# Layernorm, hierarchical attention and routed experts on one core: attention split six to ten batches instead of eight to eight

## The chip, the cores and the metric

The kernel runs on one core of a Trainium2 chip. A core has a matrix engine (TensorE, PE in the profile; its weight loads are listed as PEld), a vector engine (VectorE, DVE), an activation engine (ScalarE, ACT), GpSimd (POOL) and SyncE (SP), each with an instruction stream of its own, and 16 DMA engines that move data between device memory and the on-chip buffers. The engines wait for each other on semaphores only. The metric is the device time of one execution in microseconds (us). Smaller is better.

## The reference

The input `x` has 16 batches of 512 tokens with 256 features. Everything is float32. Cut to what matters:

```python
xn  = layernorm(x)
out = x + attention(xn) + ffn(xn)

# attention, 16 heads of 16, scale 1/4
q, k = rope(xn Wq'), rope(xn Wk');  v = xn Wv'
k1 = blocks of 32 keys @ k_lod1'           # 16 block keys per head
top 8 per query and head by q . k1, among blocks 0 to 14 and many copies of block 15
attend = picked blocks | last 128 keys, and causal
out = softmax(q k' masked by attend) v, then @ Wo'

# ffn, 8192 tokens, 32 experts, 6 per token
scores = sigmoid(xn Wg');  4 of 8 groups, 6 of the experts in them;  weights normalised, * 2.5
routed = sum over the 6 of weight * (silu(xn gate') * (xn up')) down'
shared = (silu(xn sg') * (xn su')) sd'
ffn = routed + shared
```

## The kernel before

The program has four stages, one after another, with a point where all engines meet between them.

1. `front`: layernorm and routing of all 64 token tiles (a tile is 128 tokens, so a batch is four tiles), the rotated keys and the block keys. Each of a token's six choices gets a slot, that is a row of the sorted list `xs_d`.
2. `attention(..., half=0)`, called **part 0** here: attention and the shared expert for batches 0 to 7. Its result (`part`, the residual included) goes to `part_d`. Beside it, GpSimd alone scatters the normalised rows of **all 16** batches into `xs_d`: `scatter_all` issues 33 indirect DMAs for padding (L1045), then four tiles x six choices for each batch (L1031), and `load_rows` (L1019) fetches the rows of the next batch. At its end GpSimd waits until the last rows have landed; only then can the stage end.
3. `experts`: the weights of the 32 experts are loaded, then 416 tiles of 128 rows are worked off; results go to `y_d`. It needs all rows in `xs_d`.
4. `attention(..., half=1)`, **part 1**: the same attention for batches 8 to 15. Beside it, the six expert rows of each token are gathered and added. `gather(n)` on GpSimd (L1060 to L1067) fetches the six rows of tile `summed[n]`; `add_rows` on VectorE (L1615) adds them with their weights, six dependent instructions a tile. For a tile of part 0 (an *old* tile) the target is `total`, which GpSimd loads from `part_d` (L1064) and writes to `out` (`store`, L1074). For a tile of part 1 (an *own* tile) the target is `part`, to which `output` (L1597) adds the attention later.

A batch is worked in two **units**, an even one (heads 0 to 7) and an odd one (heads 8 to 15), numbered `u = 2b + c` within a part. The order of the work is written out by hand: `stage(u)` of each engine runs `NI` = 20 **steps** `i`, and at a step it does a piece of the row maxima of unit `u + 1` (`score_max` on TensorE, L1172 to L1177, read by `maxima` on VectorE, L1572 and L1578), a piece of the exponentials of unit `u` (`score_exp` on TensorE, L1191 to L1196, read by ScalarE, L1383), and whatever else is assigned to that step. Scores go through four PSUM banks, two for the maxima and two for the exponentials: TensorE can be at most two pieces ahead of VectorE. VectorE's instruction at steps 4, 9, 14 and 19 is the one of L1572, which happens four times in each unit and so marks the steps in the trace.

`ADDS = (4, 12, 13, 18)` are the steps at which VectorE adds a tile in part 1. With eight batches and 64 tiles these are four tiles in every unit: in the even unit of batch `b` the four old tiles of batch `b`, in the odd unit the four own tiles. After step 18 of the even unit VectorE still has to do the shared expert's product of step 19 (L1476, L1480), for which TensorE waits before its query projection (L1105).

GpSimd's order in part 1 is fixed by `combine_all`: `store(n - 2)`, which for an old tile waits until that tile has been added, then `gather(n)`, which waits until tile `n - 3` has been added, since there are three gather buffers (`RG`).

```python
BH = B // 2
        for g in range(BH):
            summed += [(TB * g + q, False) for q in range(TB)] + [(TB * (BH + g) + q, True) for q in range(TB)]
```

Of the kernel before, what the change touches and what calls it, by code (L numbers as in the profile page):

```python
# [17 lines left out]
B, S, D = 16, 512, 256  # L18
T = B * S
NT = T // P  # L20
TB = S // P
# [684 lines left out]
            turns(dve, turn, beside=choice_weights)  # L706


BH = B // 2
RG = 3  # L710
H, HD = 16, 16
HU = 8
# [6 lines left out]
ADDS = (4, 12, 13, 18)  # L719
# [16 lines left out]
def attention(nc, x, xn_d, xs_d, part_d, y_d, out, ks_all, A, K, half):  # L736
# [5 lines left out]
    with ctx:  # L742
        sb = lambda n, s, d: ctx.enter_context(nc.sbuf_tensor(f"{n}_h{half}", s, d))
        ps = lambda n, s, d: ctx.enter_context(nc.psum_tensor(f"{n}_h{half}", s, d))
        sem = lambda n: K.semaphore(ctx, nc, f"{n}_h{half}")
        b0, rows = BH * half, slice(BH * half * S, BH * (half + 1) * S)
        ks_d = ks_all[b0:b0 + BH]


# [96 lines left out]
        s_ad = sem("tile_summed")  # L846
        s_ob = [sem(f"out_stored{j}") for j in range(2)]
# [3 lines left out]

        units = 2 * BH
        in_a = [(n, 0) for n in ("xT0", "xT1", "Q0", "sa0", "sb0", "sT0", "Q1")]
        in_b = []
        for u in range(-1, units):
# [5 lines left out]
            if c == 0:  # L861
                in_a += [("G0", b), ("U0", b), ("G1", b), ("U1", b)]
            if c == 1 and b + 2 < BH:
                in_a += [("xT0", b + 2), ("xT1", b + 2)]
# [8 lines left out]
            if u >= 0:  # L873
                in_b += [(f"o0_{c}", b), (f"o1_{c}", b)]
        in_b += [(n, BH - 1) for n in ("t0", "t1", "y0", "y1")]
        a, bb = Bank(in_a, 2), Bank(in_b, 1)
# [8 lines left out]

        x_v = x[b0:b0 + BH].rearrange("b (t p) n -> b p t n", p=P)
        xn_v = xn_d[rows].rearrange("(b t p) n -> b p t n", t=TB, p=P)
# [2 lines left out]
        part_t = part_d.rearrange("(t p) n -> t p n", p=P)  # L890
        out_t = out.rearrange("b (t p) n -> (b t) p n", p=P)
        summed = []
        for g in range(BH):
            summed += [(TB * g + q, False) for q in range(TB)] + [(TB * (BH + g) + q, True) for q in range(TB)]
        old = [sum(1 for k in range(n) if not summed[k][1]) for n in range(NT + 1)]
        res_v = part_v if half == 0 else out[b0:b0 + BH].rearrange("b (t p) n -> b p t n", p=P)
        block = ctx.enter_context(nc.Block())
# [119 lines left out]
        def _(pool):  # L1017
# [36 lines left out]
            def gather(n):  # L1054
                t, own = summed[n]
                r, u, o = n % RG, n // RG, old[n]
                if u > 0:
                    pool.wait_ge(s_ad, n - RG + 1)
                    pool.sem_inc(s_pass_s, 1)
                nc.gpsimd.tensor_copy(gidx[:, r, :], K.slots[:, t, :]).then_inc(s_gi, 1)  # L1060
                if not own:
                    if o >= 2:
                        pool.wait_ge(s_ob[o % 2], 16 * (o // 2))
                    pool.dma_start(total[:, o % 2, :], part_t[t]).then_inc(s_tl[o % 2], 16)  # L1064
                pool.wait_ge(s_gi, n + 1)
                for k in range(TOPK):
                    nc.gpsimd.indirect_dma_start(yk[:, r, k, :], None, y_d,  # L1067
                                                 bass.IndirectOffsetOnAxis(ap=gidx[:, r, k:k + 1], axis=0)).then_inc(s_gt[r], 16)

            def store(n):  # L1070
                t, own = summed[n]
                if not own:
                    pool.wait_ge(s_ad, n + 1)
                    pool.dma_start(out_t[t], total[:, old[n] % 2, :]).then_inc(s_ob[old[n] % 2], 16)  # L1074

            def combine_all():
                for n in range(NT):
                    if n >= 2:
                        store(n - 2)
                    gather(n)  # L1080
                for n in range(NT - 2, NT):
                    store(n)
                for r in range(2):
                    pool.wait_ge(s_ob[r], 16 * (old[NT] // 2))

            if half == 0:
                scatter_all()
# [344 lines left out]
        def _(dve):  # L1432
# [71 lines left out]
            def block_keys(b, c):  # L1504
                k1 = K.k1[:, c, bass.ds(b0 + b, 1), :]
                nc.vector.tensor_tensor(k1bd[:, :, 0:NB], k1.broadcast_to((P, HU, NB)),
                                        hmask[:, :, None].broadcast_to((P, HU, NB)), ALU.mult).then_inc(s_kb, 1)
                dve.wait_ge(s_kb, 2 * b + c + 1)
                nc.vector.tensor_copy(k1bd[:, :, NB:CAND], k1bd[:, :, NB - 1:NB].broadcast_to((P, HU, CAND - NB))).then_inc(s_k1, 1)
# [58 lines left out]
            def maxima(u, i):  # L1568
                (tiles, heads), j = IT1[i], i % 2
                dve.wait_ge(s_sR[j], FILLS * u + i // 2 + 1)  # L1570
                if len(heads) == 2:
                    ins = nc.vector.tensor_reduce(m[:, heads[0]:heads[0] + 2, 1], psS[:, j, :].rearrange("p (h n) -> p h n", h=2),  # L1572
                                                  AX.X, ALU.max)
                else:
                    at = 0
                    for t in tiles:
                        n = P * (t + 1)
                        ins = nc.vector.tensor_reduce(m[:, heads[0], t:t + 1], psS[:, j, at:at + n], AX.X, ALU.max)  # L1578
                        at += n
                ins.then_inc(s_sF[j], 1)  # L1580
# [11 lines left out]
            def output(b, v):  # L1592
                dve.wait_ge(s_xr, 16 * b + 16)
                if half == 1:
                    dve.wait_ge(s_ad, 2 * TB * (b + 1))
                dve.wait_ge(s_bR, bb.count(f"y{v}", b))
                nc.vector.tensor_tensor(part[:, 2 * v:2 * v + 2, :].rearrange("p t n -> p (t n)"),  # L1597
                                        part[:, 2 * v:2 * v + 2, :].rearrange("p t n -> p (t n)"), psB[:], ALU.add).then_inc(s_bF, 1)
# [30 lines left out]
            def stage(u):  # L1629
                b, c = divmod(u, 2)  # L1630
                exps, maxs, prep = u >= 0, u + 1 < units, u + 2 < units
                even = exps and c == 0
                for i in range(NI):
                    if maxs:
                        maxima(u + 1, i)
                    if i == 1 and exps:
                        max_rows(u, 1)
                    if i < 6 and prep:
                        rotate_part(u + 2, i)
                    if i == 6 and prep:  # L1640
                        block_keys(*divmod(u + 2, 2))
                    if i in (7, 9) and even and b > 0:
                        output(b - 1, (i - 7) // 2)
                    if 8 <= i < 12 and prep:
                        selection_part(u + 2, i - 8)
                    if i == 14 and maxs:
                        max_rows(u + 1, 0)
                    if i in (15, 16) and even:
                        shared(b, 0, i - 15)
                    if i == 17 and exps:  # L1650
                        rows_out(u, 0)
                    if i == 19 and even:
                        for piece in range(2):
                            shared(b, 1, piece)
                    if i in ADDS and exps and half == 1:
                        add_rows(b)
                if exps:
                    rows_out(u, 1)
# [117 lines left out]
```

## Time and profile before

| | |
|---|---|
| device time, median of 3 runs | 2887.14 us (2885.72 to 2894.32) |
| the profiled execution | 2893.51 us, of which the profile spans 2891.9 us |
| busy share of the span | PE 80%, VectorE 61%, GpSimd 39%, ScalarE 34% |
| mean granted TensorE clock | 0.888 of full speed |
| front | 0 to 418.6 us |
| part 0 (8 batches, all scatters) | 418.6 to 1257.8 us, 839.2 us |
| weights and experts | 1257.8 to 1948.7 us, 691.0 us |
| part 1 (8 batches, all gathers and adds) | 1948.7 to 2891.9 us, 943.2 us |

The boundaries are the first instructions of a stage: GpSimd's load of rows at 418.58 us, ScalarE's load of the expert weights at 1257.75 us, SyncE's load of the identity at 1948.73 us. The stages don't overlap, so the program's time is the sum of four, and a stage is as long as the engine that is last in it. The two parts do the same attention; part 1 is 104 us longer.

### The profile page before, as it was taken

How to read it: one execution, taken by the hardware profiler on the slowest of the kernel's cores; microseconds unless marked ns; L12 is line 12 of the kernel's file. 1: busy time of each engine (PE TensorE's matmuls, PEld its weight loads, DVE VectorE, ACT ScalarE, POOL GpSimd, SP SyncE). 2: the span in 40 equal slices, each digit the busy share in tenths (PEclk: the TensorE clock that was granted, in tenths of full speed). 3: DMA queues.
4: the chain of work that ended last, by engine and by line, in shares of the span. 5: the costliest groups of instructions: out<-in, count | busy, mean ns of one | idle time of the engine just before them, and what ended most of it. 6: DMA issues, size and time to landing. Idle time of an engine off the chain costs nothing. (4 is left out here: it accounts for less than half of the span.)

```text
span 2891.9 us, 50878 instructions
## 1 busy us (share of the span) xinstructions
PE 2319.0 (80%) x15937; PEld 1771.1 (61%) x15938; DVE 1754.5 (61%) x5929; ACT 973.2 (34%) x2190; POOL 1126.5 (39%) x1384
## 2 busy tenths in 40 slices
PE   2676636888888888929999999994888887887886
PEld 1455424566656655629999999983555565565564
DVE  5656568756665666404553333337777777777764
ACT  1111102444444444412333333321443343343443
POOL 0000016766666650004443333331436446445444
PEclk9667756999999999969999999995998999998998
DMA  5112146666666664155555555546666666656652
GB/s 149 66 66 88 66 138 176 177 180 182 178 172 178 170 154 80 37 230 161 169 170 171 168 170 170 170 151 137 145 133 136 141 137 139 142 127 138 131 129 77
DMA packets 283103, 411.96 MB, mean 142 GB/s; under 512 B 42234, under 2 KB 201859, under 8 KB 282028
## 3 DMA queue, kind: packets, MB, share of 16 engines
q1 hardware_dynamic: 182094, 223.00, 31.3%
q0 software_dynamic: 43824, 119.60, 15.1%
q10 hardware_dynamic: 57010, 67.19, 6.6%
q8 instruction: 90, 1.47, 0.2%
q14 instruction: 85, 0.70, 0.1%
HBM read 238.39 MB, written 172.43 MB: 142 GB/s over the span
## 5 line engine op out<-in xcount | busy, mean ns | idle before, releaser
L1172 PE MATMUL psS_h<-kst_h,qst_h 128*128 128x512 f32 (+3 forms) x1024 | 437.4, 447 | 86.1 <-DVE m_h L1578 52.0
L648 POOL COPY wtile<-w_gate_up 128x512 f32 x416 | 256.9, 647 | 605.8 <-PE psG L616 384.5
L1578 DVE TENSOR_REDUCE m_h<-psS_h 128x1 f32<-128x512 f32 (+2 forms) x768 | 365.2, 504 | 194.3 <-PE psS_h L1177 182.1
L1031 POOL DMA_INDIRECT xs_d<-xns_h,idx_h x384 | 385.5, 1004 | 205.4 <-issue 112.4
L1067 POOL DMA_INDIRECT yk_h<-y_d,gidx_h x384 | 378.8, 987 | 119.1 <-issue 108.9
L616 PE MATMUL psG<-xT,wtile 128*128 128x128 f32 x3328 | 407.4, 276 | 0.0
L1191 PE MATMUL psS_h<-qst_h,kst_h 128*128 128x512 f32 (+3 forms) x1024 | 397.7, 411 | 3.0 <-ACT p0T_h L1383 1.4
L1383 ACT ACTIVATE p1T_h<-psS_h 128x512 f32<-128x512 f32 x384 | 230.7, 603 | 498.4 <-PE psS_h L1196 496.2
L616 PEld LDWEIGHTS psG<-xT,wtile 128*128 128x128 f32 x3328 | 389.7, 193 | 0.5 <-DVE xT L684 0.4
L1172 PEld LDWEIGHTS psS_h<-kst_h,qst_h 128*128 128x128 f32 x1024 | 217.0, 212 | 127.4 <-DVE m_h L1578 62.4
L690 DVE TENSOR_TENSOR hT<-gate,psG 128x256 f32<-128x256 f32 x208 | 87.7, 421 | 298.1 <-ACT gate L660 298.1
L1383 ACT ACTIVATE p0T_h<-psS_h 128x512 f32<-128x512 f32 x256 | 151.7, 596 | 319.0 <-PE psS_h L1196 316.9
L1356 ACT ACTIVATE diag_h<-const_b_h,spart_h 128x128 bf16<-128x128 bf16 x768 | 236.2, 390 | 0.0
L1177 PE MATMUL psS_h<-const_b_h 128*128 128x128 bf16 x1024 | 233.2, 236 | 0.0
L1196 PE MATMUL psS_h<-const_b_h 128*128 128x128 bf16 x1024 | 225.5, 230 | 0.0
L684 DVE COPY xT<-psX 128x512 f32<-128x512 f32 x208 | 143.4, 689 | 118.0 <-PE psX L605 117.9
L626 PE MATMUL psY<-w_down,hT 128*128 x832 | 214.1, 380 | 0.1
L1191 PEld LDWEIGHTS psS_h<-qst_h,kst_h 128*128 128x128 f32 x1024 | 210.3, 205 | 5.9 <-ACT p1T_h L1383 2.4
L660 ACT ACTIVATE gate<-psG 128x256 f32<-128x256 f32 x208 | 79.9, 384 | 348.4 <-PE psG L616 348.4
L1175 PE MATMUL psS_h<-const_b_h,diag_h 128*128 128x128 bf16 x768 | 186.6, 243 | 0.0
L1194 PE MATMUL psS_h<-diag_h,const_b_h 128*128 128x128 bf16 x768 | 182.9, 238 | 0.0
L1572 DVE TENSOR_REDUCE m_h<-psS_h 128x2 f32<-128x512 f32 x128 | 87.8, 686 | 143.7 <-PE psS_h L1177 143.5
(178 smaller groups left out, 4035.3 us busy)
## 6 DMA issues: line engine op xcount, KB each, us to landing
xrow<-xs_d SPq DMA_DIRECT2D x208, 256.0 KB, 2.7
y_d<-yrow ACTq DMA_DIRECT2D x208, 256.0 KB, 2.1
kst_h<-k_split SPq DMA_DIRECT2D x256, 128.0 KB
qst_h<-q_split SPq DMA_DIRECT2D x256, 128.0 KB
k_split<-ksp SPq DMA_DIRECT2D x64, 256.0 KB
q_split<-split_h SPq DMA_DIRECT2D x64, 256.0 KB, 2.3
xin<-in_x SPq DMA_DIRECT2D x16, 512.0 KB, 6.2
xn_d<-xnorm SPq DMA_DIRECT2D x16, 512.0 KB, 4.6
```

The lines of the kernel that those rows point to most:

```text
L616: ins = nc.tensor.matmul(psG[:, d, m, P * i:P * i + P], wtile[:, (j - 1) % R, i, k, I * m:I * m + I], xT[:, d, i, k, :], start=(k == 0), s ...
L626: ins = nc.tensor.matmul(psY[:, d, D * i:D * i + D], hT[:, d, P * i:P * i + P], w_down[:, bass.ds(e, D)], start=True, stop=True)
L648: nc.gpsimd.tensor_copy(wtile[:, j, i], w_all[:, :, bass.ds(cols["v"][2 * j + i], 2 * I)]).then_inc(s_wt[i], 1)
L1031: nc.gpsimd.indirect_dma_start(xs_d, bass.IndirectOffsetOnAxis(ap=idx[:, c, t, k:k + 1], axis=0), xns[:, c, t, :], None).then_inc(s_sc[c], 16)
L1067: nc.gpsimd.indirect_dma_start(yk[:, r, k, :], None, y_d, bass.IndirectOffsetOnAxis(ap=gidx[:, r, k:k + 1], axis=0)).then_inc(s_gt[r], 16)
L1172: nc.tensor.matmul(psS[:, j, at:at + n], qst[c][:, h, P * t:P * t + P], kst[c][:, h, 0:n], start=True, stop=False)
L1177: ins = nc.tensor.matmul(psS[:, j, at + n - P:at + n], ident_b, caus_qk, start=False, stop=True)
L1191: nc.tensor.matmul(psS[:, j, at:at + n], kst[c][:, h, P * t:P * t + P], qst[c][:, h, P * t:S], start=True, stop=False)
L1196: ins = nc.tensor.matmul(psS[:, j, at:at + P], ident_b, caus_kq, start=False, stop=True)
L1356: ins = nc.scalar.activation(diag[:, c, at, :], ident_b, ACT.Copy, scale=spart[:, c, at:at + 1])
L1383: nc.scalar.activation(out, src, ACT.Exp, scale=float(HD) ** -0.5).then_inc(s_sF[j], 1)
L1578: ins = nc.vector.tensor_reduce(m[:, heads[0], t:t + 1], psS[:, j, at:at + n], AX.X, ALU.max)
```

## The change

`PARTS = (6, 10)` takes the place of `BH = B // 2`: part 0 works on batches 0 to 5, part 1 on batches 6 to 15. There are 24 old tiles now instead of 32, and 40 own ones. The old tiles are dealt out over the ten batches of part 1 by `before`: batches get 2, 2, 3, 2, 3, 2, 2, 3, 2 and 3 of them, always at the first of the steps in `ADDS`, so steps 4 and 12, or 4, 12 and 13, of the even units. Odd units keep their four own tiles. `ends[b]` is the number of tiles that are added when batch `b` of the part is done, and is what `output` waits for. `scatter_all` is unchanged: all 16 batches are scattered beside part 0.

```diff
-BH = B // 2
+PARTS = (6, 10)
...
-        b0, rows = BH * half, slice(BH * half * S, BH * (half + 1) * S)
+        BH, b0 = PARTS[half], sum(PARTS[:half])
+        rows = slice(b0 * S, (b0 + BH) * S)
...
-        for g in range(BH):
-            summed += [(TB * g + q, False) for q in range(TB)] + [(TB * (BH + g) + q, True) for q in range(TB)]
+        before = [TB * PARTS[0] * g // PARTS[1] for g in range(PARTS[1] + 1)]
+        ends = []
+        for g in range(PARTS[1]):
+            summed += [(t, False) for t in range(before[g], before[g + 1])] + [(TB * (PARTS[0] + g) + q, True) for q in range(TB)]
+            ends.append(len(summed))
...
-                    pool.wait_ge(s_ob[r], 16 * (old[NT] // 2))
+                    pool.wait_ge(s_ob[r], 16 * len(range(r, old[NT], 2)))
...
                 if half == 1:
-                    dve.wait_ge(s_ad, 2 * TB * (b + 1))
+                    dve.wait_ge(s_ad, ends[b])
...
-                    if i in ADDS and exps and half == 1:
+                    if i in ADDS and exps and half == 1 and (c == 1 or ADDS.index(i) < before[b + 1] - before[b]):
                         add_rows(b)
```

In the order of the changed kernel every line from `before = ` on stands four lines lower (L1619 for L1615).

VectorE, part 1, even unit of the second batch, from step 17 to the first step of the odd unit. `m_h` are the row maxima, `shT_h` the shared expert, `total_h` an old tile's sum, `on_h` the attention's rows. Before:

```order
1563 L1578 TENSOR_REDUCE m_h<-psS_h 128x1 x2
1564 L1586 RECIPROCAL rs_h<-psB_h 128x16
1565 L1588 TENSOR_TENSOR on_h<-psB_h,rs_h 128x4x64
1566 L1578 TENSOR_REDUCE m_h<-psS_h 128x1 x2
1567 L1615 SCALAR_TENSOR_TENSOR total_h<-yk_h,weights,total_h 128x256 x6
1568 L1572 TENSOR_REDUCE m_h<-psS_h 128x2
1569 L1476 SCALAR_TENSOR_TENSOR shT_h<-shT_h,psA_h 128x512
1570 L1480 SCALAR_TENSOR_TENSOR shT_h<-shT_h,psA_h 128x512
1571 L1586 RECIPROCAL rs_h<-psB_h 128x16
```

The same place in the changed kernel:

```order
1376 L1582 TENSOR_REDUCE m_h<-psS_h 128x1 x2
1377 L1590 RECIPROCAL rs_h<-psB_h 128x16
1378 L1592 TENSOR_TENSOR on_h<-psB_h,rs_h 128x4x64
1379 L1582 TENSOR_REDUCE m_h<-psS_h 128x1 x2
1380 L1576 TENSOR_REDUCE m_h<-psS_h 128x2
1381 L1480 SCALAR_TENSOR_TENSOR shT_h<-shT_h,psA_h 128x512
1382 L1484 SCALAR_TENSOR_TENSOR shT_h<-shT_h,psA_h 128x512
1383 L1590 RECIPROCAL rs_h<-psB_h 128x16
```

The six additions between steps 18 and 19 are gone from this and from every other even unit.

GpSimd, part 1, the end of its stream: `yk_h` are the gathered rows, `out<-total_h` is the store of an old tile, `total_h<-part_d` its load. Before:

```order
284 L1074 DMA out<-total_h 128x256
285 L1060 COPY gidx_h<-slots 128x6
286 L1064 DMA total_h<-part_d 128x256
287 L1067 DMA yk_h<-y_d,gidx_h 128x256 x6
288 L1074 DMA out<-total_h 128x256
289 L1060 COPY gidx_h<-slots 128x6
290 L1067 DMA yk_h<-y_d,gidx_h 128x256 x6
291 L1074 DMA out<-total_h 128x256
292 L1060 COPY gidx_h<-slots 128x6
293 L1067 DMA yk_h<-y_d,gidx_h 128x256 x6
294 L1060 COPY gidx_h<-slots 128x6
295 L1067 DMA yk_h<-y_d,gidx_h 128x256 x6
```

The same place in the changed kernel:

```order
268 L1078 DMA out<-total_h 128x256
269 L1064 COPY gidx_h<-slots 128x6
270 L1068 DMA total_h<-part_d 128x256
271 L1071 DMA yk_h<-y_d,gidx_h 128x256 x6
272 L1078 DMA out<-total_h 128x256
273 L1064 COPY gidx_h<-slots 128x6
274 L1071 DMA yk_h<-y_d,gidx_h 128x256 x6
275 L1078 DMA out<-total_h 128x256
276 L1064 COPY gidx_h<-slots 128x6
277 L1071 DMA yk_h<-y_d,gidx_h 128x256 x6
278 L1064 COPY gidx_h<-slots 128x6
279 L1071 DMA yk_h<-y_d,gidx_h 128x256 x6
```

The rows read alike, but the stores wait for other tiles. Before, the store ahead of the first own gather of the last batch (row 288) waits for the tile that is added at step 13, and the next one (row 291) for the tile of step 18. Now the first (row 272) waits for the tile of step 12 and the next (row 275) for the tile of step 13.

## Rows read from the trace of the kernel before

**Rows 1.** Busy (us, PE, PEld, DVE, ACT, POOL, PEclk, DMA, GB/s): parts 0, 1.

```profile
418.58:1257.75 839.17, 697.13 (x4944) 481.67 (x4944) 522.83 (x2022) 354.14 (x833) 435.38 (x450) 0.91 0.58 150
1948.73:2891.90 943.17, 735.66 (x4944) 507.70 (x4944) 698.40 (x2408) 355.06 (x833) 430.47 (x512) 0.88 0.60 132
```

**Rows 2.** Same view, even units of part 0, from step 4: u=2, u=12.

```profile
593.89:648.56 54.67, 48.30 (x329) 32.64 (x328) 33.10 (x128) 22.71 (x55) 38.38 (x41) 0.94 0.65 177
1085.16:1139.96 54.80, 48.43 (x329) 32.66 (x328) 33.10 (x128) 22.72 (x55) 0.00 (x0) 0.94 0.39 77
```

**Rows 3.** The same view, even units of part 1: u=2 and u=12.

```profile
2139.64:2198.43 58.79, 50.15 (x329) 33.64 (x329) 44.27 (x152) 22.71 (x55) 28.52 (x35) 0.91 0.63 136
2693.34:2749.69 56.35, 48.22 (x329) 32.63 (x329) 44.16 (x153) 22.71 (x55) 27.47 (x34) 0.94 0.61 136
```

**Rows 4.** Same view, odd units: part 0 u=11, part 1 u=1, u=11.

```profile
1040.99:1085.16 44.17, 37.67 (x293) 27.30 (x292) 29.55 (x124) 21.42 (x50) 22.62 (x22) 0.92 0.56 139
...
2087.82:2139.64 51.82, 40.99 (x293) 29.35 (x292) 40.38 (x147) 21.82 (x50) 26.39 (x31) 0.88 0.67 146
2642.28:2693.34 51.06, 39.73 (x293) 28.72 (x292) 40.38 (x147) 21.53 (x50) 24.34 (x28) 0.90 0.61 128
```

**Rows 5.** Even unit u=10 of part 0, from steps 4, 9, 14, 19.

```profile
986.22:1000.53 14.31, 13.71 (x92) 11.56 (x92) 6.83 (x28) 6.00 (x16) 8.47 (x10) 1.00 0.44 147
1000.53:1018.00 17.47, 14.34 (x88) 8.05 (x87) 10.94 (x70) 5.59 (x13) 13.30 (x14) 0.80 0.85 218
1018.00:1027.86 9.86, 9.37 (x62) 6.23 (x62) 6.44 (x14) 5.12 (x13) 7.62 (x8) 1.00 0.40 141
1027.86:1041.00 13.14, 11.00 (x92) 6.81 (x92) 8.90 (x19) 6.01 (x14) 4.19 (x7) 1.00 0.86 161
```

**Rows 6.** Even unit u=10 of part 1 likewise; last: u=12 from step 19.

```profile
2582.47:2596.79 14.32, 13.72 (x92) 11.58 (x92) 9.55 (x35) 6.00 (x16) 5.42 (x7) 1.00 0.24 82
2596.79:2613.97 17.18, 14.04 (x96) 8.37 (x95) 16.40 (x81) 5.83 (x14) 2.72 (x4) 0.90 0.81 166
2613.97:2628.32 14.35, 11.96 (x92) 7.21 (x90) 9.26 (x20) 6.55 (x15) 10.31 (x12) 1.00 0.45 117
2628.32:2642.28 13.96, 10.91 (x53) 6.68 (x54) 8.96 (x19) 4.32 (x11) 10.79 (x14) 0.76 0.91 173
2738.03:2749.69 11.66, 8.49 (x66) 5.42 (x59) 8.88 (x20) 4.92 (x12) 9.06 (x11) 1.00 1.03 173
```

**Rows 7.** The instructions of L1031: duration in ns, first and last start.

```profile
L1031 POOL DMA_INDIRECT xs_d<-xns_h,idx_h x384: 968/972/1962, 464.6 to 1069.1; - x192
```

**Rows 8.** Instructions in order of time where part 0 ends: start, duration, instruction.

```profile
1254.40 0.36 SPq L924 DMA_DIRECT2D part_d<-part_a_h  x1
1257.75 0.40 ACTq L470 DMA_DIRECT2D w_gate_up<-in_gate_upT  x1
```

**Rows 9.** u=14 from step 4 to 19, then to the end: both parts.

```profile
1179.70:1213.97 34.27, 33.17 (x230) 23.14 (x230) 14.58 (x29) 14.46 (x35) 0.00 (x0) 1.00 0.10 32
1213.97:1254.38 40.41, 31.94 (x246) 21.25 (x245) 6.75 (x13) 15.09 (x27) 0.00 (x0) 0.96 0.01 1
2800.96:2839.33 38.37, 35.50 (x250) 24.21 (x253) 25.44 (x54) 15.54 (x36) 18.31 (x24) 1.00 0.30 94
2839.33:2888.44 49.11, 32.52 (x232) 22.02 (x224) 18.17 (x38) 14.00 (x25) 21.81 (x25) 0.83 0.22 62
```

**Rows 10.** GpSimd in order of time, the last two stores of old tiles.

```profile
2834.22 0.60 POOL L1074 DMA_DIRECT2D out<-total_h  x1
2842.76 0.60 POOL L1074 DMA_DIRECT2D out<-total_h  x1
```

**Rows 11.** VectorE in order of time: u=14's step 12; the last tile.

```profile
2820.26 3.08 DVE L1615 SCALAR_TENSOR_TENSOR total_h<-yk_h,weights,total_h 128x256 f32<-128x256 f32 x6
...
2869.07 3.09 DVE L1615 SCALAR_TENSOR_TENSOR part_a_h<-yk_h,weights,part_a_h 128x256 f32<-128x256 f32 x6 [4.14 <-DMA yk_h<-y_d,gidx_h]
```

**Rows 12.** The chain that ended last: the last gather and its landing.

```profile
2866.18 2.77 DMA yk_h<-y_d,gidx_h
```

## The prediction

> **What bounds the kernel now.** I read the times by stage first. The stages follow each other, so each has its own last engine, and the whole-span shares say little. Part 0 takes 839.2 us, part 1 943.2 us, with the same TensorE instructions in both (4944 matmuls); VectorE is busy 522.8 us in the one and 698.4 us in the other, which is the adding of expert rows [rows 1]. What matters is what a batch costs in each part, and where inside a batch the additions cost anything.
>
> So I read the time between VectorE's marks (steps 4, 9, 14, 19 of a unit). In part 0 an even unit takes 54.7 to 54.8 us (first and last of six, u=2 to 12) [rows 2], an odd one 44.2 us [rows 4]. In part 1 the even units take 58.8 to 56.4 us (first and last of six; the one of rows 6 takes 59.8 us; their mean is 58.3) [rows 3, 6], the odd ones 51.8 to 51.1 us (first and last of six, mean 52.0) [rows 4]. Four tiles of additions thus cost 3.6 us in an even unit and about 8 us in an odd one.
>
> The even unit taken apart shows where. From step 4 to 9, 14.31 us without additions and 14.32 with one tile. From step 9 to 14, 17.47 without and 17.18 with two. VectorE goes from 10.9 to 16.4 us busy there and nothing gets longer: these three tiles are free. From step 14 to 19, 9.86 without and 14.35 with the tile of step 18; from 19 to the next 4, 13.14 against 13.96 in this unit, with TensorE at 0.76 of its clock, and 11.66 in another, at full clock [rows 5, 6]. The whole price of an even unit lies behind step 18.
>
> Part 0's end is set by attention: SyncE issues its last store at 1254.40, and the weight load starts 3.35 us later [rows 8]. GpSimd starts its last scatter at 1069.1 [rows 7], 185 us earlier. That cover is what the change uses up.
>
> **Part 0: two batches fewer.** Six batch periods from step 4 of u=2 (593.89, [rows 2]) to step 4 of u=14 (1179.70, [rows 9]) are 585.8 us. A full period, even and odd, is 54.8 + 44.2 = 99.0; the last one is shorter as there is nothing left to prepare for it, and taking out two of the full ones takes out some 197 us. Attention would issue its last store at 1254.4 - 197 = 1057.4. The scatters don't move: all 16 batches are still scattered, 384 instructions, GpSimd waits for nothing that attention does, and attention doesn't feel them (54.8 us in u=12 without any, 54.7 in u=2 with 38.4 us of GpSimd beside it [rows 2]). The last one starts at 1069.1 and takes 0.97; then it has to land. A gather of the same 128 rows lands 2.77 us after its start [rows 12]; with 2.8 to 4 us and 0.4 us for the meeting, the weights are loaded at about 1073.2 instead of 1257.75. Part 0 gives **-184.6 us**, not -197: scatter ends last by some 12 us. Bounds: GpSimd works without attention's transfers beside it in its last 15 us and may end up to 4 us earlier, or land up to 4 us later (-188 to -181).
>
> The Trainium skill ("DMA: Bandwidth & Descriptors", section "Anatomy of one DMA — SWDGE (gpsimd) path") puts about 2.0 us of fixed cost on such a DMA, most of it the receipt of the write, longer where the target is device memory. A scatter writes to device memory, the gather of rows 12 reads from it, so by this the landing is rather above than below 2.8 us; the trace agrees on the size.
>
> Weights and experts are untouched. TensorE is idle before the experts in both kernels.
>
> **Part 1: two batches more, step 18 of the even units free.** From step 4 of u=2 (2139.64, [rows 3]) to step 4 of u=14 (2800.96, [rows 9]) six pairs of units take 661.3 us. In the changed kernel eight pairs lie there.
> - Each even unit loses the tile of step 18, and six of ten also that of step 13. Step 13 was free [rows 5, 6], so it gives nothing. Step 18 gives the 3.6 us back: six pairs become 661.3 - 21.6 = 639.7.
> - What is late next in that stretch? TensorE: it is busy 9.37 of 9.86 us there in part 0 [rows 5], so there is no more to gain.
> - Two pairs more cost 54.8 + 52.0 = 106.8 each, +213.6. Odd units keep their four tiles and their price.
> - Together +192.0 us. To the first even unit, which has no earlier batch's output in it, I give nothing.
>
> GpSimd has more room than before: 64 tiles of gathers over ten batches, at about 8.5 us each (two stores of old tiles with one gather between: 2834.22 to 2842.76 [rows 10]), are some 54 us of a 107 us period. No old tile is needed at step 18 any more, which was the one whose gather started latest. The old tiles' loads and stores fall from 32 to 24; they ran on GpSimd's idle time, so nothing. The loads and stores of two more batches on SyncE's queue are in the price of a pair.
>
> **The end of part 1.** Here gathers are last. The stretch from step 19 of the last even unit to the end takes 49.1 us in part 1 against 40.4 in part 0, and from step 4 to 19 38.4 against 34.3 [rows 9]: 12.8 us in all. VectorE waits 4.14 us for a gather ahead of the last tile [rows 11], as GpSimd has run without a pause since 2834.22: the first own gather of the last batch may start only when the store of the tile of step 13 is out, the next after that of step 18 [rows 10]. In the changed kernel these are the tiles of steps 12 and 13. I count from step 4 of the last even unit (2800.96). The addition of the tile of step 12 ended at 2823.3, +22.4 [rows 11]. Before, the third gather after 2842.76 started its last instruction at 2866.18 [rows 10, 12], so a gather is 8.1 to 8.5 us; four of them from +22.7 have their last instruction at about +54.6, landing at +57.4. Before it landed at 2866.18 + 2.77 = 2868.95, +68.0 [rows 12]. VectorE's last addition, 3.1 us, then ends at +60.5, where part 0 has the same unit's last rows at about +62: the wait is gone. The tail becomes part 0's 74.7 plus about 1.6, my share for steps 12 and 13 of the 4.1 us that steps 4 to 19 take longer in part 1, since here no selection work hides them: 76.3 for 87.5, **-11 us**. Bounds: 0, if another gather takes the place, to -12.8.
>
> **Sum.** -184.6 + 192.0 - 11 = -3.6 us. Against the profiled execution 2893.5 becomes 2890; against the median of the runs shown, 6.4 us lower, 2887.1 becomes **2883.5**. That is 0.12%, less than the 0.3% (8.7 us) that a measurement of this kernel can tell from no change. Nearly everything cancels: attention leaves a stage where it costs 99 us a batch and goes to one where it costs 107.
>
> **Rivals.**
> - *The clock comes back (faster).* In part 1 TensorE is granted 0.88 against 0.91 [rows 1]; odd units have 0.88 and 0.90 against 0.92 [rows 4], and the stretch of rows 6 that follows the stall of step 18 took 13.96 us at 0.76 and 11.66 at 1.00. If the missing stall leaves the odd unit behind it at full clock, and that is worth 2 us a batch (about the difference of those two rows), nine batches give another -18: 2865. Against it: odd units have VectorE busy 40.4 of 51 to 52 us with waits between dependent additions, so they are not TensorE's to speed up. Chance 0.18. The Trainium skill ("TensorE: Matmul & The Clock Gate", section "A second HAM failure mode: psum-queue depth-cycling") has this mechanism: short idles of TensorE while it cycles through PSUM banks let the clock go back and forth, which costs throughput beyond the idles. The trace agrees in the even unit, where the row at 0.76 follows a stall.
> - *Every tile costs the same wherever it stands (slightly slower).* 11.5 us for eight tiles, so 1.44 a tile; a batch with 6.4 tiles costs 99.0 + 9.2 = 108.2 instead of 106.8, eight of them +11: 2895. Rows 5 and 6 speak against it, as steps 4 to 14 don't get longer. Chance 0.10.
> - *The price stays in the even unit (slower).* The long stretch behind step 14 is the queue left by the additions of steps 12 and 13, which remain, and not the tile of step 18. Then each of eight even units keeps its 3.6 us, +29: 2912. It decides from the time of mark 14: VectorE would have to reach it late, and it doesn't (17.18 against 17.47). Chance 0.07.
> - *The tail stays* because the last gathers are still late: +11, 2894. Chance 0.10.
> - *Scatters end much later than attention*, by more than 20 us, because they were slowed by something that the shorter part adds. Nothing is added. Chance 0.03.
> - *It doesn't do what it says.* The order shows the additions gone from step 18; 64 tiles are still added.
>
> **How the numbers follow.** The forecast has 0.52; it reaches from 2876 to 2890 with the bounds of the landing, the tail and half a microsecond for each of eight pairs. With the clock's 2865 below and the two rivals near 2895 above, 0.8 is held by 2865 to 2896. Faster by over 0.3% (below 2878.5): the clock's 0.18 and 0.10 of the forecast, 0.28. Slower by over 0.3% (above 2895.8): 0.07 and 0.03, and 0.04 of the rivals near 2895, 0.14. Within: 0.58.
>
> **What would show it.** Part 0 ends with GpSimd's scatter, at 1070 to 1077, after a last store of attention at about 1057. The even units of part 1 take 54.5 to 55.5 us, with 9.9 us from step 14 to 19, the odd ones 52. VectorE waits for no gather at the end, and the tail from step 4 of the last even unit is 76 us. Wrong would be: odd units that get shorter, even units at 58, a part 0 that ends at attention, or gathers that VectorE waits for at step 4 or 12.

## The result, and the profile after

| | before | changed |
|---|---|---|
| device time, median | 2887.14 us | 2873.3 us (15 runs, 2856.97 to 2882.63) |
| ratio, 95% interval | | 0.9952 (0.9933 to 0.997) |
| the profiled execution | 2893.51 us | 2873.3 us, span 2871.6 us |
| front | 418.6 us | 417.7 us |
| part 0 | 839.2 us | 650.9 us |
| weights and experts | 691.0 us | 690.45 us |
| part 1 | 943.2 us | 1112.6 us |

The changed kernel is faster by 13.8 us, 0.48%, which is more than the 0.3% that can be told from no change. The forecast was 3.6 us. The time is inside the forecast's range of 2865 to 2896 us, but "faster by over 0.3%", which is what came, had a chance of only 0.28. The spans of the two profiled executions differ by 20.3 us, as before's was 6.4 us above its median; part of each difference below is that.

The three later stages of the changed kernel, in the view by stretches of time with the columns of [rows 1]: part 0, experts, part 1.

```profile
417.69:1068.55 650.86, 526.26 (x3708) 362.52 (x3708) 397.24 (x1522) 265.77 (x625) 431.22 (x450) 0.90 0.62 170
1068.55:1759.00 690.45, 645.28 (x4992) 612.65 (x4992) 273.39 (x464) 202.72 (x417) 256.11 (x416) 0.97 0.55 180
1759.00:2871.60 1112.60, 899.24 (x6180) 623.40 (x6180) 820.97 (x2908) 442.96 (x1041) 416.00 (x496) 0.90 0.57 124
```

Part 0 is 188.3 us shorter (839.17 in [rows 1]), part 1 169.4 us longer (943.17). Where part 0 ends, in order of time (start, duration, instruction; POOL is GpSimd), the answer to [rows 8]:

```profile
1056.50 0.37 SPq L928 DMA_DIRECT2D part_d<-part_a_h  x1
1056.61 0.97 POOL L1035 DMA_INDIRECT xs_d<-xns_h,idx_h  x1 [0.30 <-issue]
1068.55 0.40 ACTq L470 DMA_DIRECT2D w_gate_up<-in_gate_upT  x1
```

Attention's last store is at 1056.50, where 1057.4 was forecast. GpSimd's last scatter starts beside it and not 12 us later, yet the next stage starts 12 us after both. Before, attention's last store was followed by the next stage after 3.35 us [rows 8].

Part 1 in the same view by stretches: the even units u=2 and u=16, the odd units u=3 and u=15, each from step 4, which answer to [rows 3, 4]. Then u=18 from step 4 to 19 and to the last rows, which answers to [rows 9].

```profile
1947.93:2003.31 55.38, 48.68 (x329) 32.80 (x329) 38.52 (x141) 22.69 (x55) 19.15 (x23) 0.94 0.57 123
2690.79:2744.48 53.69, 47.34 (x329) 31.94 (x329) 38.53 (x141) 22.69 (x55) 19.16 (x23) 0.97 0.58 127
...
2003.31:2053.47 50.16, 39.68 (x293) 28.77 (x292) 40.20 (x147) 21.51 (x50) 19.47 (x23) 0.90 0.61 125
2637.33:2690.79 53.46, 42.76 (x293) 30.05 (x292) 40.19 (x147) 21.81 (x50) 19.50 (x23) 0.85 0.57 117
...
2793.66:2829.53 35.87, 33.68 (x230) 23.30 (x230) 22.72 (x48) 14.45 (x35) 17.46 (x22) 1.00 0.31 96
2829.53:2868.24 38.71, 30.25 (x246) 20.10 (x245) 18.23 (x37) 15.07 (x27) 15.35 (x17) 1.00 0.19 56
```

The eight even units from u=2 to u=16 take 53.6 to 55.4 us, mean 54.5, where they took 58.3. The eight odd ones from u=3 to u=17 take 49.2 to 53.5 us, mean 51.2, where those from u=3 to u=13 took 51.9. The tail is 35.9 + 38.7 = 74.6 us for 87.5. An even unit taken apart (u=10, from steps 4, 9, 14, 19) is within 0.3 us of that of part 0 in each stretch [rows 5], and no longer that of [rows 6]:

```profile
2371.53:2385.85 14.32, 13.72 (x92) 11.58 (x92) 9.55 (x34) 5.99 (x16) 6.69 (x8) 1.00 0.31 102
2385.85:2403.57 17.72, 14.61 (x88) 8.20 (x87) 13.66 (x75) 5.59 (x13) 2.95 (x5) 0.81 0.76 144
2403.57:2413.43 9.86, 9.37 (x62) 6.23 (x62) 6.44 (x13) 5.11 (x13) 7.61 (x9) 1.00 0.42 123
2413.43:2426.56 13.13, 10.99 (x92) 6.80 (x91) 8.88 (x18) 6.00 (x14) 1.90 (x2) 1.00 0.75 120
```

Some rows of before that the prediction had not used now matter. VectorE in order of time, before, the start of the tile of step 18 in the even unit u=6; in brackets the idle time ahead of it and what ended it:

```profile
2404.46 1.01 DVE L1615 SCALAR_TENSOR_TENSOR total_h<-yk_h,weights,total_h 128x256 f32<-128x256 f32 x2 [2.78 <-DMA yk_h<-y_d,gidx_h]
```

VectorE waits 2.78 us there for the gathered rows. It does so in each of the six even units from u=2 to u=12: 1.67, 0.76, 2.78, 2.25, 1.87 and 0.65 us, 10.0 in all. GpSimd in order of time shows why (before, u=6):

```profile
2388.93 0.58 POOL L1074 DMA_DIRECT2D out<-total_h  x1 [13.38 <-DVE total_h L1615]
2389.51 0.22 POOL L1060 COPY gidx_h<-slots 128x6 uint32<-128x6 uint32 x1
2392.87 0.56 POOL L1064 DMA_DIRECT2D total_h<-part_d  x1 [3.14 <-DMA out<-total_h]
2393.74 1.01 POOL L1067 DMA_INDIRECT yk_h<-y_d,gidx_h  x1 [0.31 <-issue]
...
2401.57 0.96 POOL L1067 DMA_INDIRECT yk_h<-y_d,gidx_h  x1 [0.30 <-issue]
```

GpSimd idles 13.38 us until VectorE has added the tile of step 12, stores it, waits 3.14 us for that store to free the `total` buffer, loads the next old tile, and only then gathers for step 18. The last of the six gathers starts at 2401.57, 2.9 us before VectorE goes on. So a second theory stood against the prediction's: what cost the even units was a late gather, that is the two `total` buffers, and not the addition at step 18. If that holds, six and ten batches are a dear way to be rid of it.

### The profile page after: what moved, and what is told of

Its sections match the earlier page's. It is cut to its first block and busy times, and to the rows that moved or that the text cites. A ratio compares the mean times of both kernels' runs of the same rounds, so it can differ in the third digit from the quotient of the medians.

```text
span 2871.6 us, 50862 instructions
## 1 busy us (share of the span) xinstructions
PE 2310.9 (80%) x15937; PEld 1766.8 (62%) x15938; DVE 1751.2 (61%) x5929; ACT 972.3 (34%) x2190; POOL 1107.1 (39%) x1368
## 5 line engine op out<-in xcount | busy, mean ns | idle before, releaser
L1035 POOL DMA_INDIRECT xs_d<-xns_h,idx_h x384 | 381.3, 993 | 198.0 <-issue 112.2
L690 DVE TENSOR_TENSOR hT<-gate,psG 128x256 f32<-128x256 f32 x208 | 87.5, 421 | 297.5 <-ACT gate L660 297.5
```

The lines of the kernel that those rows point to most:

```text
L1035: nc.gpsimd.indirect_dma_start(xs_d, bass.IndirectOffsetOnAxis(ap=idx[:, c, t, k:k + 1], axis=0), xns[:, c, t, :], None).then_inc(s_sc[c], 16)
```

## The experiments

Each ratio is against the kernel before, run on the same chip; it is taken over all the runs and can differ from the ratio of the two medians by 0.2%. The median of before was 2881.68 us beside the first four kernels, 2889.68 beside the next four, and 2883.53 beside the last three. "Even" and "odd" are units of part 1, marked as in the prediction; where one number stands for them it is what most of them take, and the last odd unit, up to 2 us shorter, is mostly left out. Each diff is cut to what matters, against the changed kernel; `EVEN` gives the steps of an even unit's old tiles by their number, and works through the `if` line of the first diff in each kernel that has it.

### The placing of the tiles, without the batches

The first kernel has eight and eight batches again, with the four old tiles of an even unit added at steps 4, 6, 12 and 13. The second keeps six and ten, and moves an old tile back to step 18.

```diff
-PARTS = (6, 10)
+PARTS = (8, 8)
+EVEN = {4: (4, 6, 12, 13)}
...
-if i in ADDS and exps and half == 1 and (c == 1 or ADDS.index(i) < before[b + 1] - before[b]):
+if exps and half == 1 and i in (ADDS if c == 1 else EVEN[before[b + 1] - before[b]]):
```

> Parts of eight and eight as before, all four old tiles of every even unit kept, but at steps 4, 6, 12 and 13: only the tile of step 18 is moved, to step 6. Place theory (an even unit's price lies behind step 18, and the tail waits for a gather that starts behind the last even unit's step 18): even units of part 1 take 54.5 us instead of 58.3, the tail from step 4 of the last even unit about 76 us instead of 87.5, part 0 stays at 839; in all about -25 and -11, so about 2850. Count theory (what matters is how many tiles a unit has): even units stay at 58 us, no change beyond the tail, 2875 to 2887.

```diff
 PARTS = (6, 10)
+EVEN = {2: (4, 18), 3: (4, 12, 18)}
```

> The changed kernel with the last old tile of every even unit put back on step 18 (two tiles: steps 4 and 18; three: 4, 12 and 18). Place theory: even units of part 1 go from 54.5 to about 58 us, ten of them +35, and the tail is again late by about 11: 2873 becomes about 2918. Count theory: the same number of tiles, so 2873.

| | time, median | ratio (95%) | even | odd |
|---|---|---|---|---|
| eight and eight, no tile at step 18 | 2917.07 us | 1.011 (1.0055 to 1.0164) | 60.6 to 65.1 | 50.2 to 53.6 |
| six and ten, a tile at step 18 | 2891.39 us | 1.0026 (1.0 to 1.0052) | 54.6 to 56.5 | 51.8 to 52.8 |

The first is the surprise of the study: without the tile at step 18 the even units get longer. In it u=8 from step 9 to 14, and VectorE's tile of step 13, and the sum of VectorE's waits ahead of its additions (us, times):

```profile
2500.96:2523.46 22.50, 15.66 (x100) 9.11 (x99) 16.49 (x81) 7.17 (x16) 14.37 (x18) 0.82 0.83 194
...
2520.46 3.09 DVE L1620 SCALAR_TENSOR_TENSOR total_h<-yk_h,weights,total_h 128x256 f32<-128x256 f32 x6 [5.24 <-DMA yk_h<-y_d,gidx_h]
...
  DMA yk_h<-y_d,gidx_h: 48.6, 9
```

The stretch takes 22.5 us instead of 17.2. Each even unit now waits for a gather ahead of step 13, 4.5 to 8.3 us, since its fourth tile is wanted five steps earlier and GpSimd can't start its gather earlier. The forecast of 2850 us had looked at the steps only. So in eight and eight batches the steps alone can't be had: the additions need gathers in time.

The second shows the price of the tile itself. Its u=10 from step 14 to 19 and on to step 4:

```profile
2415.77:2428.16 12.39, 11.17 (x82) 7.14 (x85) 9.17 (x19) 6.20 (x14) 0.00 (x0) 1.00 0.06 18
2428.16:2439.84 11.68, 9.24 (x78) 5.89 (x71) 8.90 (x20) 4.92 (x12) 8.65 (x11) 1.00 1.02 183
```

12.4 + 11.7 = 24.1 us against 9.9 + 13.1 = 23.0 in the changed kernel: a tile at step 18 whose rows are there costs 1.1 us, not 3.6. The time lost, some 21 us against the changed kernel, is that tile (6.4 us over the eight even units, less than eight times 1.1, as two of them take 1.0 us less from step 9 to 14), odd units of 52.0 us for 51.2 (6.7 us over eight), and a tail of 82.5 us for 74.6, in which VectorE waits 2.72, 4.70 and 4.07 us for gathers.

### Seven and nine batches

```diff
-PARTS = (6, 10)
+PARTS = (7, 9)
+EVEN = {3: (4, 12, 13), 4: (4, 6, 12, 13)}
```

> Parts of seven and nine, 28 old tiles at steps 4, 12 and 13 (the last batch has four, at 4, 6, 12 and 13). If the changed kernel loses in part 0 because GpSimd ends it, attention ends part 0 here again: last store at about 1155.5, weight load 3.3 us later at about 1159, 90 us later than in the changed kernel, while part 1 is one pair of units shorter, 105.7. So 15 us faster than the changed kernel, about 2858. If part 0 of the changed kernel was not held up by GpSimd, the pair costs 99 in part 0 and 106 in part 1 and this kernel is only 7 us faster, 2866.

Measured: 2869.17 us, ratio 0.9954 (0.9932 to 0.9976), the same as six and ten. Part 0 ends with attention, 3.35 us behind its last store as before, and GpSimd's exit is covered:

```profile
1156.29 0.36 SPq L929 DMA_DIRECT2D part_d<-part_a_h  x1
1159.64 0.40 ACTq L470 DMA_DIRECT2D w_gate_up<-in_gate_upT  x1
```

The forecast was 2858 us for the case in which attention ends part 0 again, and that case came. What part 0 gives, 8.7 us less behind attention's last store, is lost in the tail, which takes 82.5 us for 74.6: the last batch has four old tiles, and the one of step 13 waits for its gather:

```profile
2808.73 1.52 DVE L1620 SCALAR_TENSOR_TENSOR total_h<-yk_h,weights,total_h 128x256 f32<-128x256 f32 x3 [4.31 <-DMA yk_h<-y_d,gidx_h]
```

### When GpSimd leaves part 0

The changed kernel with one instruction more, which marks when GpSimd has passed its last waits for the scatters.

```diff
                 pool.wait_ge(s_pad, 16 * (E + 1))
+                nc.gpsimd.memset(padi[:, 0:1], 0)
```

> The changed kernel with one small memset on GpSimd behind its last waits of part 0, as a time mark. In the changed kernel the last scatter starts at 1056.6, no data moves after about 1060, and the weight load comes at 1068.55. If the rows' landing (the receipt on the semaphore) is what is late, the memset stands at 1067 to 1068 and the weights follow within 1 us. If GpSimd has its rows in time and takes long to leave the stage, the memset stands at about 1060 and the weights follow 8 us later.

One run, 2869.22 us. In order of time:

```profile
1052.20 0.97 POOL L1035 DMA_INDIRECT xs_d<-xns_h,idx_h  x1 [0.30 <-issue]
1054.65 0.10 POOL L1057 MEMSET padi_h<- 128x1 uint32 x1 [1.48 <-DMA xs_d<-xns_h,idx_h]
1063.17 0.40 ACTq L470 DMA_DIRECT2D w_gate_up<-in_gate_upT  x1
```

The last scatter has landed 2.45 us after its start. The weights are loaded 8.5 us after the mark. What GpSimd or the meeting of the engines does in these 8.5 us no row shows; the mark says only that they are not the landing. The kernels of six and ten batches agree: from the start of the last scatter to the weight load they take 11.0 to 12.0 us (four of them, this one included). Before, attention came last and needed 3.35 us. The Trainium skill ("DMA: Bandwidth & Descriptors", section "Anatomy of one DMA — SWDGE (gpsimd) path") puts some 2.0 us of fixed cost on a DMA that GpSimd issues; 2.45 us for the scatter agrees.

### A third buffer for old tiles

`total` gets three buffers instead of two, and GpSimd stores tile `n - 3` ahead of gather `n`. A buffer elsewhere is shared to make room (`qf = r1`); the last line of the table has the same sharing and gains nothing, so the gain is not the sharing's. First with eight and eight batches and the steps of before, so this is the kernel before with this one change; then also without step 18; then with seven and nine, and with six and ten batches.

```diff
+NL = 3
-            total = sb("total", [P, 2, D], F32)
+            total = sb("total", [P, NL, D], F32)
...
-                    if n >= 2:
-                        store(n - 2)
+                    if n >= NL:
+                        store(n - NL)
...
-                    target = total[:, o % 2, :]
+                    target = total[:, o % NL, :]
```

> The kernel before (eight and eight, old tiles at steps 4, 12, 13, 18) with a third buffer for old tiles, so that a gather waits for the store of the tile three earlier and not two (the room for it: the rotated queries lie in r1's place). Late-gather theory (an even unit's price in the kernel before is mostly the wait for the gather of step 18's tile, 0.65 to 2.8 us a unit, and what follows from it, beside 1.1 us for the tile itself): even units 55.5 us instead of 58.3, the tail 78 instead of 87.5, in all -30, about 2852. Work theory (it is VectorE's added work at step 18): even units stay at 58, only the tail gets shorter, 2872.

> The same with the tile of step 18 at step 6, as in the run that took 2917. If that run lost by gathers that came too late for step 13 (5 us a unit), they are in time here: even units 54.6, tail 76, about 2844. If four tiles ahead of step 14 are too much work for VectorE, even units stay above 58 us and it takes 2880 or more.

> Parts of seven and nine with the third buffer. No even unit of the seven-and-nine kernel waited for a gather, so the late-gather theory expects its time again, 2869, at most 3 less in the tail.

> The changed kernel (six and ten) with the third buffer for old tiles and nothing else. Late-gather theory (what the change gave back in part 1 was the waiting of and behind step 18, and with gathers in time it costs more than it gives, by what GpSimd adds at the end of part 0 and by the dearer batches of part 1): its time stays at the changed kernel's, about 2870, 0.993 to 0.996 of the kernel before, and it is 20 to 25 us slower than eight and eight with the same buffer (0.987). If the dealing out has a gain of its own, it comes on top of the buffer's: about 2834, 0.982.

| third buffer and | time, median | ratio (95%) | even | odd |
|---|---|---|---|---|
| eight and eight, steps of before | 2847.8 us | 0.987 (0.9838 to 0.9901) | 55.6 | 50.2 |
| the same, old tiles at 4, 6, 12, 13 | 2847.39 us | 0.9843 (0.9824 to 0.9862) | 55.6 | 50.2 |
| seven and nine | 2864.81 us | 0.9916 (0.9899 to 0.9932) | 54.5 to 55.1 | 50.2 to 53.5 |
| six and ten (the changed kernel otherwise) | 2875.62 us | 0.9969 (0.9953 to 0.9985) | 53.6 to 55.3 | 50.1 to 53.6 |

The first line settles it. The kernel before, with gathers in time, gains 1.3%, nearly three times what the change gives. Its even unit u=8 whole (55.6 us, where even units took 58.3 in the mean), then u=8 from step 14 to 19 and from 19 to 4; then the tail; then the sum of VectorE's waits for gathers, 24.4 us in 9 waits before:

```profile
2445.08:2500.64 55.56, 47.79 (x328) 32.44 (x328) 44.02 (x152) 22.69 (x55) 27.57 (x33) 0.97 0.68 156
2476.57:2488.98 12.41, 10.82 (x75) 6.63 (x78) 9.20 (x20) 5.93 (x14) 9.70 (x12) 1.00 0.39 112
2488.98:2500.64 11.66, 9.20 (x77) 5.87 (x70) 8.88 (x19) 4.91 (x12) 8.43 (x10) 1.00 1.04 191
2761.70:2837.67 75.97, 65.34 (x474) 44.41 (x473) 43.74 (x90) 29.53 (x61) 33.90 (x41) 0.98 0.27 81
...
  DMA yk_h<-y_d,gidx_h: 1.9, 1
```

GpSimd, same unit, the first and last gather for the tile of step 18, which VectorE adds at 2485.96:

```profile
2452.57 1.01 POOL L1072 DMA_INDIRECT yk_h<-y_d,gidx_h  x1 [0.30 <-issue]
...
2458.95 0.95 POOL L1072 DMA_INDIRECT yk_h<-y_d,gidx_h  x1 [0.30 <-issue]
```

They are out 27 us ahead of their use, where they were 2.9 us ahead. Of the 3.8 us by which the change shortens an even unit, 58.3 - 55.6 = 2.7 is the late gather, and 55.6 - 54.5 = 1.1 the tile; the second kernel of the study gave the same 1.1. The waits themselves are 1.7 us a unit in the mean; the rest is what follows them, as in the row of before with the clock at 0.76 [rows 6], where this kernel has 1.00 and 11.66 us. Its odd units gain as well: from u=3 on they take 50.1 us in the mean where they took 51.9. The tail is 76.0 us with four old tiles in the last batch as before, so that too was the buffers and not the number of tiles. The second line agrees with the first: with gathers in time, steps 4, 6, 12, 13 cost an even unit 55.6 us as well.

With the gathers in time in all of them, eight and eight batches take 0.987, seven and nine 0.9916, six and ten 0.9969: about 0.5%, some 14 us, for each batch moved. That is not the price of a batch, though. By the profiled executions seven and nine take 20.7 us more than eight and eight, and about 16 of them are the seven odd units from u=3 on, which take 2.3 us more each. Their stretch from step 14 to 19 takes 10.0 us at a granted clock of 1.00 in eight and eight (u=3 to u=11), and 11.5 or 13.0 us at 0.85 or 0.74 in five of the seven of seven and nine. The next experiments have both divisions again with other steps for the own tiles; there that stretch has a clock of 1.00 in all odd units of seven and nine, and the two divisions take the same time. Six and ten pay, beside some 9 us in the odd units, 9.6 us more between attention's last store and the weights, since GpSimd ends part 0.

The buffer gives the changed kernel nothing (0.9969 and 0.9952, the intervals overlap). So the change and the buffer remove the same wait.

### The own tiles

The steps of the odd units were left as they were by all of these. The next kernels move their four tiles away from `ADDS = (4, 12, 13, 18)`, first with seven and nine batches, then with eight and eight; old tiles at 4, 6, 12, 13 (or three of them), third buffer in all.

```diff
-ADDS = (4, 12, 13, 18)
+ADDS = (1, 13, 17, 19)
```

> The same, with the own tiles of the odd units at steps 1, 13, 17 and 19 instead of 4, 12, 13 and 18. Place theory (a tile costs nothing where TensorE is what the stretch waits for, and its full 3.1 us where VectorE is): steps 1 and 19 lie in stretches with 4 to 5 us of VectorE idle, steps 4 and 12 in stretches that VectorE fills; odd units 46 us instead of 51.3, nine of them -45, about 2825. Work theory (3.1 us of additions cost about the same anywhere): 2869.

> Eight and eight, third buffer, old tiles at steps 4, 6, 12, 13, own tiles at 1, 13, 17, 19. The odd units' steps gave 36 us over nine batches with seven and nine, so 32 over eight here: 2847 becomes about 2815, ratio 0.974. Work theory: no gain, 2847.

```diff
-ADDS = (1, 13, 17, 19)
+ADDS = (6, 13, 17, 19)
```

> The same with the own tile of step 1 at step 6 of the odd unit. At step 1 it made the stretch from step 19 of the even unit 3.0 us longer (16.1 for 13.1). If steps 4 to 9 of the odd unit have room once step 4's tile is gone (8.9 us with the queue of step 19 in it), the pair gets 1 to 2 us shorter, about 2805; if not, it costs its 3.1 us there and nothing changes, 2815.

| own tiles at | batches | time, median | ratio (95%) | even | odd |
|---|---|---|---|---|---|
| 1, 13, 17, 19 | 7 and 9 | 2828.34 us | 0.9783 (0.9766 to 0.9799) | 57.5 to 57.7 | 44.8 to 45.5 |
| 1, 13, 17, 19 | 8 and 8 | 2825.51 us | 0.98 (0.9775 to 0.9824) | 58.3 to 58.9 | 43.0 to 45.2 |
| 6, 13, 17, 19 | 8 and 8 | 2814.22 us | 0.9756 (0.9733 to 0.9779) | 55.1 to 55.3 | 44.2 to 46.1 |

An odd unit falls from between 50.2 and 53.5 us to 44.9, almost part 0's 44.2 [rows 4], by steps alone; part of it is the clock, which is now 1.00 from step 14 to 19 in each of them. That is also why seven and nine gain more by these steps than eight and eight, whose odd units had that clock already: 0.974 was forecast for the second line and 0.98 came. Seven and nine (0.9783) and eight and eight (0.98) can't be told apart here, so the moved batch costs nothing that shows. But the tile of step 1 is met by the even unit's last stretch, step 19 to 4, here u=8 of the seven and nine kernel, which took 13.1 us:

```profile
2387.53:2403.64 16.11, 10.99 (x87) 6.84 (x87) 11.68 (x25) 5.69 (x14) 4.36 (x6) 0.91 0.63 106
```

That is 3.0 us more, the length of an addition. At step 6 it is nearly free: the odd unit's stretch from step 4 to 9 takes 9.0 us in the mean with it, and 8.2 in the kernel of the second line without. The pair u=8 and u=9 of the last kernel:

```profile
2433.89:2489.18 55.29, 47.99 (x327) 32.38 (x326) 44.18 (x152) 22.68 (x55) 30.34 (x36) 0.97 0.70 173
2489.18:2535.11 45.93, 38.82 (x293) 27.96 (x292) 40.41 (x148) 21.30 (x50) 23.53 (x29) 0.89 0.68 133
```

101.2 us for this pair, 99.4 to 101.2 in all, where a pair took 110.3 before. The pairs of part 0, which add nothing, take 97.3 to 98.9 us in the profile of before: some two us for eight additions. This kernel, eight and eight batches as before, is the fastest of all: 2814.22 us, 2.4% under the kernel before.

## Why the prediction was inside its range and the likeliest case was not what came

- **Part 0, attention.** Forecast 1057.4 for the last store, measured 1056.50. Right.
- **Part 0, the end.** "The last one starts at 1069.1 and takes 0.97; then it has to land", with 2.8 to 4 us and 0.4 us for the meeting. The sum was near (-188.3 for -184.6), but by two errors that cancel. The last scatter started at 1056.61: from first to last the scatters took 604 us in the profile of before and 590 to 600 us in those of the changed kernel and the first four experiments, so 1069.1 was one draw at the long end. GpSimd's waits for the rows that it scatters (`xns_h<-xn_d`) differ, 92.1 us before and 84.9 in the changed kernel, and so does the busy time of the scatters, 385.5 and 381.3; so the scatters do move. The length of part 0 alone doesn't set it: the first experiment has eight batches there and 599.6 us. And leaving the stage takes 8.5 us behind the landing, not 0.4. The bound of "up to 4 us earlier" was too narrow for the scatters; for the exit there was no row, and attention's 3.35 us [rows 8] was the nearest, not used.
- **Even units.** Forecast 54.7 to 54.8 us with 9.9 from step 14 to 19, measured 54.5 and 9.86. The size was right and the cause wrong: "Step 18 gives the 3.6 us back" took all of it for the tile's own price. The runs show 1.1 us for the tile and 2.7 for its late gather. The row that says so was in the trace of before (2.78 us of idle time ahead of step 18's tile); I had looked for such waits in the tail only. The sentence on GpSimd that it has "more room" because its work fills 54 of 107 us was true as a mean and said nothing of when its gathers may start.
- **Odd units.** "Odd units keep their four tiles and their price." This failed: 51.2 for 51.9 us. Most of it, 0.5 us, lies from step 4 to 9, which takes 11.4 us in the mean for 11.9. Unit u=3 from step 4 to 9, before and changed:

```profile
2198.43:2210.38 11.95, 9.17 (x53) 7.52 (x52) 8.79 (x34) 4.43 (x11) 9.09 (x11) 0.71 0.48 145
...
2003.31:2014.50 11.19, 8.44 (x59) 6.97 (x58) 8.75 (x34) 4.71 (x12) 5.20 (x6) 0.85 0.30 95
```

  The granted clock is 0.71 in the one and 0.85 in the other. So the rival "the clock comes back" was right in its direction and too large: it had 2 us a batch, and it was at most 0.7. What holds the clock down behind an even unit stays open: with a tile at step 18 and no wait ahead of it, odd units take 50.1 us in the mean in eight and eight batches (third buffer) and 52.0 in six and ten.

  From step 14 to 19 there is more to have, and the change did not get it: 10.9 us in the mean before and 10.9 after, but 10.0, 11.4 to 11.5 or 13.0 us from unit to unit for the same instructions. Changed kernel, u=3 and u=1:

```profile
2031.06:2041.05 9.99, 8.30 (x65) 5.43 (x69) 8.00 (x18) 5.01 (x12) 7.86 (x10) 1.00 0.42 119
...
1923.99:1935.48 11.49, 9.80 (x65) 6.44 (x69) 7.97 (x18) 4.13 (x10) 8.92 (x11) 0.85 0.42 120
```

  The granted clock is 1.00 in the one and 0.85 in the other, with 8.3 and 9.8 us of TensorE busy. The rival was argued down because odd units "are not TensorE's to speed up", and this stretch is. The Trainium skill ("TensorE: Matmul & The Clock Gate", section "A second HAM failure mode: psum-queue depth-cycling") has the clock going back and forth where TensorE idles shortly between PSUM banks. The clock does go back and forth here; but TensorE idles 1.7 us in both rows, so they don't show that the idles are what moves it. Why the drop falls in this stretch in some units and not in others stays open.
- **The stretch of eight pairs.** Forecast +192.0, measured +184.4 (845.7 us for 661.3): 6.1 us of the 7.6 are the odd units, the rest even ones at 54.5. The first units of part 1 took 2.0 us less, which I had given nothing.
- **The tail.** Forecast 76.3, measured 74.6. The working holds row by row: the last gather's last instruction starts at +54.6 from step 4 of u=18, as forecast, and VectorE's last addition ends at +60.5. That "the wait is gone" was nearly so, and the 1.6 us for the additions of steps 12 and 13 were not there. VectorE's last addition in the changed kernel:

```profile
2851.10 3.09 DVE L1619 SCALAR_TENSOR_TENSOR part_a_h<-yk_h,weights,part_a_h 128x256 f32<-128x256 f32 x6 [1.28 <-DMA yk_h<-y_d,gidx_h]
```

  It still waits 1.28 us, with 14 us to go until the last rows, so it sets nothing.
- **The rivals.** "Every tile costs the same" and "the price stays in the even unit" fell: even units are at 54.5. "The tail stays" fell here, but came in part in the two kernels with a late tile in the last batch and two `total` buffers (82.5 us each, of 87.5). "Scatters end much later" did not come.

By the profiled executions the miss is 16.7 us: 0.9 in front, 3.7 in part 0, 0.5 in the experts, 11.6 in part 1 (2.0 first units, 7.6 pairs, 2.0 tail and last store). 6.4 of the 16.7 is before's profile lying above its median. The sign of the result hung on a few us in sums of 190; the range was made for that and held.

## What to carry to other kernels

When an operation seems to cost more than its own length, look at what ended the idle time just ahead of it in each place where it stands, not only where the program ends. Ask whether its data was there; here one more buffer, which let the gathers start a tile earlier, gave nearly three times what moving work between stages gave, and with it in place the moved kernels were the slower ones. Before a batch is moved to a stage where it costs more, ask whether what pays for it can be had otherwise, and price the end of the stage it leaves with the engine that will then be last. And look at the clock of each stretch before a difference between two kernels is put down to the work: with one set of steps a moved batch seemed to cost 14 us, with another nothing. The steps at which additions stand were worth 0.9% on top of the buffer's gain (0.9756 for 0.9843 in eight and eight batches): the same tiles cost an odd unit 6 us at four steps (50.2 for 44.2) and about 1 us at four others.

## What the runs showed of the hardware that was not expected

- GpSimd as the last engine of a stage with indirect DMAs: 8.5 us from the instruction behind its last wait to the next stage's first (1054.65 to 1063.17, one execution); 11.0 to 12.0 us from the start of its last scatter, in four kernels. SyncE as the last: 3.35 us from its last store.
- A stretch of TensorE with the same work takes 10.0 us at a granted clock of 1.00, 11.5 at 0.85, and 13.0 at 0.74 (u=3 and u=1 of the changed kernel, u=5 with seven and nine batches and the third buffer):

```profile
2221.43:2234.42 12.99, 11.30 (x65) 7.13 (x69) 8.00 (x19) 4.14 (x10) 9.94 (x13) 0.74 0.41 117
```

- The same 384 scatters take 590 to 605 us from first to last in executions of kernels that don't differ in them.
